# Feed-forward part of a fused layer: half-block order on all engines, eight banks, three result tiles, token mixing moved from GpSimd to ScalarE

### What does this kernel compute?

```python
def attn(x, W):                        # x: (8, 2048, 1024), W: (2048, 1024)
    kv = x @ W.T
    K, V = kv[..., :1024], kv[..., 1024:]
    scores = einsum('bqd,bkd->bqk', x, K) + causal_mask
    return x + einsum('bqk,bkd->bqd', softmax(scores), V)

def ffn(x, W_r, W_k, W_v, mu_r, mu_k):
    x_prev = x shifted by one token, zeros first
    xr = mu_r * x + (1 - mu_r) * x_prev
    xk = mu_k * x + (1 - mu_k) * x_prev
    r = sigmoid(xr @ W_r.T)
    k = square(relu(xk @ W_k.T))
    return r * (k @ W_v.T)

x = layernorm(x + attn(x, W))
x = layernorm(x + ffn(x, ...))
```

### What does the change do?

The feed-forward part gets one order by half blocks on VectorE, ScalarE, GpSimd and SyncE: in each half block the two next units are taken, one after the first quarter and one after the second. From product 14 on the banks take turns by eight (the two that the attention's transposes used are added). A third `OUT` tile is laid over the fifth staging tile, and the mixed units use the four others in turn; their loads are issued up to four units ahead. GpSimd's `change` is gone: ScalarE multiplies the token by mu (`scale`), and VectorE adds (1 - mu) times the token before, with 1 - mu made once. The weight halves of the next stage are loaded one by one between the stores, where they were loaded in bursts at the end of a block.

```diff
-    OUT = [at(f"OUT{i}", [128, 512], F32, o) for i, o in enumerate([oD + 6 * KB, oD + 8 * KB])]
+    OUT = [at(f"OUT{i}", [128, 512], F32, o) for i, o in enumerate([oD + 6 * KB, oD + 8 * KB, oST + 4 * STG_B])]
...
+    BANKS8 = (4, 5, 2, 3, 6, 7, 0, 1)
     def bank(n, k):
-        return PS[BANKS[(7 * n + ORDER_P.index(k)) % 6]]
+        t = 7 * n + ORDER_P.index(k)
+        return PS[BANKS[t % 6] if t < 14 else BANKS8[(t - 14) % 8]]
...
# GpSimd
-        def change(x):
-            pair_free(gp.wait_ge, x)
-            for e, n in enumerate(range(*N[f"m{x}"])):
-                st = STG[n % NST]
-                gp.wait_ge(ld_st[n % NST], 16 * (n // NST + 1))
-                gp.tensor_tensor(tp(x)[:, e * 512:(e + 1) * 512], st[:, 1:513], st[:, 0:512],
-                                 op=ALU.subtract).then_inc(g_d, 1)
# ScalarE
+        def scale(x):
+            mu = MUK if x < 16 else MUR
+            pair_free(sc.wait_ge, x)
+            for e, n in enumerate(range(*N[f"m{x}"])):
+                cc = x % 4 + 4 * (1 - e)
+                landed(sc.wait_ge, n)
+                sc.activation(out=tp(x)[:, e * 512:(e + 1) * 512], in_=STG[PLACE[n]][:, 1:513],
+                              func=AF.Identity, scale=mu[:, cc:cc + 1]).then_inc(a_mx, 1)
# VectorE, mix
-                ve.wait_ge(g_d, 2 * x + e + 1)
-                ve.scalar_tensor_tensor(t, t, mu[:, cc:cc + 1], STG[n % NST][:, 0:512],
+                ve.wait_ge(a_mx, 2 * x + e + 1)
+                ve.scalar_tensor_tensor(t, STG[PLACE[n]][:, 0:512], mu1[:, cc:cc + 1], t,
                                         op0=ALU.mult, op1=ALU.add).then_inc(v_mx, 1)
# VectorE, the order of the feed-forward part (before: one list for block 0, one for 1 to 7, one for 8 to 11)
+        for b in range(12):
+            for u in range(2):
+                n, k, y = 2 * b + u, 4 * u, 4 * b + 4 + 2 * u
+                quarter(b, k)
...
+                if y < 48:
+                    low_unit(y)
+                u2(n)
+                if y + 2 < 32:
+                    mix(y + 2)
+                u3(n)
...
+                quarter(b, k + 1)
+                u4(n)
+                if y < 48:
+                    low_unit(y + 1)
+                quarter(b, k + 2)
+                if y + 3 < 32:
+                    mix(y + 3)
+                if n < 23:
+                    quarter(b, k + 3)
# SyncE, in each half block
+                def store(k):
+                    store_out(8 * b + k)
+                    if k in (0, 2, 3, 5, 6) and b % 4 < 3:
...
+                        if i < 14:
+                            load_half(s + 1, (0, 1, 4, 5, 3, 6, 2)[i // 2], i % 2, ld_w[s + 1])
...
+                if s < 2:
+                    store(4 * u)
+                    refill(y)
+                    store(4 * u + 1)
+                    store(4 * u + 2)
+                    refill(y + 1)
+                    store(4 * u + 3)
```

More of the change, by code:

```diff
@@ L131, in build_program @@
     SQ = [at(f"SQ{i}", [128, 1], F32, oM + 1264 + 4 * i) for i in range(2)]
+    MUR1 = at("MUR1", [128, NCH], F32, oM + 1272)
+    MUK1 = at("MUK1", [128, NCH], F32, oM + 1304)
     ZERO = at("ZERO", [128, 512], F32, oX)
@@ L147, in build_program @@
     ld_wg = sem("ld_wg")
-    ld_t, st_o = ([sem(f"{n}{i}") for i in range(2)] for n in ("ld_t", "st_o"))
+    ld_t = [sem(f"ld_t{i}") for i in range(2)]
+    st_o = [sem(f"st_o{i}") for i in range(3)]
     ld_r, ld_x1, st_y = ([sem(f"{n}{i}") for i in range(NROW)] for n in ("ld_r", "ld_x1", "st_y"))
@@ L165, in build_program @@
     a_st, a_p, a_pt, a_exp, a_xt = sem("a_st"), sem("a_p"), sem("a_pt"), sem("a_exp"), sem("a_xt")
-    a_w, a_ac, a_u1, a_y = sem("a_w"), sem("a_ac"), sem("a_u1"), sem("a_y")
+    a_w, a_mx, a_ac, a_u1, a_y = sem("a_w"), sem("a_mx"), sem("a_ac"), sem("a_u1"), sem("a_y")
     a_re, a_ka, a_sig = sem("a_re"), sem("a_ka"), sem("a_sig")
     a_sm, a_nm, a_sq = sem("a_sm"), sem("a_nm"), sem("a_sq")
-    g_rs, g_nb, g_d, g_s, g_add = sem("g_rs"), sem("g_nb"), sem("g_d"), sem("g_s"), sem("g_add")
+    g_rs, g_nb, g_s, g_add = sem("g_rs"), sem("g_nb"), sem("g_s"), sem("g_add")
     g_step, g_zero = sem("g_step"), sem("g_zero")
@@ L219, in build_program, with landed @@
         mixed(x)
+    PLACE, NTH, OLD, last = [], [], [], {}
+    for n in range(len(CH)):
+        i = n % NST if n < N["m0"][0] else (n - N["m0"][0]) % 4
+        PLACE.append(i)
+        OLD.append(last.get(i))
+        NTH.append(1 if OLD[n] is None else NTH[OLD[n]] + 1)
+        last[i] = n
+    def landed(wait, n):
+        wait(ld_st[PLACE[n]], 16 * NTH[n])
     n_plain = list(itertools.accumulate(1 if c[0] == "st" else 0 for c in CH))
@@ L289, in build_program, with kept @@
     BANKS = (0, 1, 2, 3, 6, 7)
+    BANKS8 = (4, 5, 2, 3, 6, 7, 0, 1)
     def bank(n, k):
-        return PS[BANKS[(7 * n + ORDER_P.index(k)) % 6]]
+        t = 7 * n + ORDER_P.index(k)
+        return PS[BANKS[t % 6] if t < 14 else BANKS8[(t - 14) % 8]]
+    def kept(wait, n):
+        for i in range(3):
+            wait(st_o[i], 16 * ((n - i + 2) // 3))
     def product_read(wait, n, k):
@@ L332, in load, with load_half @@
         def load(n):
-            if n >= NST:
-                old = CH[n - NST]
+            if OLD[n] is not None:
+                old = CH[OLD[n]]
                 if old[0] == "st":
-                    sy.wait_ge(v_st, plain(n - NST))
+                    sy.wait_ge(v_st, plain(OLD[n]))
                 elif old[0] == "m":
                     sy.wait_ge(v_mx, old[2] + 1)
-                elif n - NST == N[f"u{old[2]}"][0]:
+                elif OLD[n] == N[f"u{old[2]}"][0]:
                     store_unit(old[2])
-            dst = STG[n % NST] if CH[n][0] == "m" else STG[n % NST][:, 0:512]
-            sy.dma_start(out=dst, in_=CH[n][1]).then_inc(ld_st[n % NST], 16)
+            dst = STG[PLACE[n]] if CH[n][0] == "m" else STG[PLACE[n]][:, 0:512]
+            sy.dma_start(out=dst, in_=CH[n][1]).then_inc(ld_st[PLACE[n]], 16)
+        def load_half(s, m, h, done):
+            src = wc_d[s, h, m, :, :].rearrange("(c p) w -> p c w", p=128)
+            sy.dma_start(out=W[s][m][:, h], in_=src).then_inc(done, 16)
         def load_slot(s, m, done):
-            src = wc_d[s, :, m, :, :].rearrange("h (c p) w -> p h c w", p=128)
             for h in range(2):
-                sy.dma_start(out=W[s][m][:, h], in_=src[:, h]).then_inc(done, 16)
+                load_half(s, m, h, done)
         def load_unit(x):
@@ L369, in store_out @@
                 dst = ka_d[r0:r0 + 256, t0:t0 + 256].rearrange("(t p) s -> p t s", p=128)
-                sy.dma_start(out=dst, in_=OUT[o % 2].rearrange("p (t s) -> p t s", s=256)).then_inc(st_o[o % 2], 16)
+                sy.dma_start(out=dst, in_=OUT[o % 3].rearrange("p (t s) -> p t s", s=256)).then_inc(st_o[o % 3], 16)
             else:
@@ L373, in store_out @@
                 dst = r_d[t0 + u * 128:t0 + u * 128 + 128, j * 512:(j + 1) * 512]
-                sy.dma_start(out=dst, in_=OUT[o % 2]).then_inc(st_o[o % 2], 16)
+                sy.dma_start(out=dst, in_=OUT[o % 3]).then_inc(st_o[o % 3], 16)
         def row0(g):
@@ L385, in load_rows @@
                 sy.wait_ge(pe_m[(6, 7, 4)[g // 2]], 16)
-            for i in range(2):
-                sy.wait_ge(st_o[i], 16 * (16 + 4 * (g // 4 + 1)))
+            kept(sy.wait_ge, 40 + g // 4 * 8)
             t = row0(g)
@@ L430, in sync_program @@
             load_slot(0, m, ld_wg)
-        load_unit(5)
+        for x in (5, 6, 7):
+            load_unit(x)
         for b in range(12):
             s = b // 4
[L435 to L483, removed]
@@ new lines, in sync_program, with refill @@
+            for u in range(2):
+                y, t = 4 * b + 4 + 2 * u, 2 * (b - 8) + u
+                def refill(y):
+                    x = y + 4 if y + 4 < 32 else y + 2
+                    if 32 <= x < 48 or y + 4 < 32:
+                        if x == 8:
+                            for i in range(2):
+                                sy.wait_ge(st_xt[i], 16 * 16)
+                        if x == 32:
+                            kept(sy.wait_ge, 32)
+                        load_unit(x)
+                def store(k):
+                    store_out(8 * b + k)
+                    if k in (0, 2, 3, 5, 6) and b % 4 < 3:
+                        i = 5 * (b % 4) + (0, 2, 3, 5, 6).index(k)
+                        if i == 0 and b == 0:
+                            sy.wait_ge(pe_pv, 40)
+                            sy.wait_ge(pe_s, 40)
+                        elif i == 0:
+                            sy.wait_ge(pe_m[3], 8)
+                        if i < 14:
+                            load_half(s + 1, (0, 1, 4, 5, 3, 6, 2)[i // 2], i % 2, ld_w[s + 1])
+                    if b == 7 and 4 <= k < 7:
+                        load_rows(2 * k - 8)
+                        load_rows(2 * k - 7)
+                if s < 2:
[5 more added lines that the diff above has]
+                    store(4 * u + 3)
```

(207 more changed lines are left out.)

### What does the profiler show before the change?

The page is one execution under the profiler, slowest core; times in us unless marked ns, Lnnn a source line. Parts: engine busy times, 40 slices in busy tenths (PEclk is TensorE's granted clock), DMA queues, the critical chain, the costliest instruction groups (busy, mean ns, idle before and its releaser), DMA issues.

```text
span 1223.0 us, 18516 instructions; the slowest of 8 cores (1206.4 to 1223.0 us)
## 1 busy us (share of the span) xinstructions
PE 1166.1 (95%) x6264; PEld 614.1 (50%) x6264; DVE 624.4 (51%) x901; ACT 409.0 (33%) x673; POOL 369.4 (30%) x420
## 2 busy tenths in 40 slices
PE   7999999999999999999999989899998999789996
PEld 3444444444444555455545558788843444334442
DVE  4654453531021332355555647767667675367764
ACT  4543231411010122133322323444443333235565
POOL 0000000000000010011115527666556753358874
PEclk9999999999999999999999999999999999999998
DMA  7826535530000121456578374556533646645753
GB/s 189 216 75 198 152 98 171 155 99 23 1 35 1 53 84 33 117 161 195 168 201 240 119 221 141 140 181 182 156 104 112 215 164 175 198 170 175 239 184 143
DMA packets 105836, 173.87 MB, mean 142 GB/s; under 512 B 7952, under 2 KB 59408, under 8 KB 105744
## 3 DMA queue, kind: packets, MB, share of 16 engines
q1 hardware_dynamic: 98416, 147.00, 40.5%
q0 software_dynamic: 7328, 25.69, 6.4%
HBM read 108.18 MB, written 64.49 MB: 141 GB/s over the span
## 4 chain that ended last, share of the span: by engine, by line
PE 59%; POOL 12%; DMA 10%; issue 7%; DVE 6%; ACT 3%; SPq 1%; DVEq 0%; POOLq 0%; ACTq 0%
PE ps L637 15%; PE ps L639 15%; PE ps L638 15%; DMA r<-OUT 4%; POOL SU L542 3%; POOL SU L541 3%; PE ps L791 2%; PE ps L792 2%; PE ps L796 2%; PE ps L794 2%; PE ps L795 2%; PE ps L793 2%; POOL SU L540 2%; DVE TP L970 2%; DMA STG<-x1t 2%
## 5 line engine op out<-in xcount | busy, mean ns | idle before, releaser
L1018 DVE TENSOR_TENSOR OUT<-SN,ps 128x512 f32<-128x512 f32 x96 | 65.5, 684 | 78.8 <-DMA r<-OUT 41.6
L499 POOL DMA_DIRECT2D Z<-xtok x16 | 8.8, 553 | 301.4 <-PE ps L639 287.7
L520 POOL TENSOR_TENSOR TP<-STG 128x512 f32<-128x512 f32 x64 | 75.0, 1193 | 24.8 <-DMA STG<-x1t 13.3
L583 POOL DMA_DIRECT2D x1t<-XTS x32 | 24.6, 770 | 161.7 <-ACT XTS L1256 161.2
L1241 ACT ACTIVATE PROB<-ps,NEGM 128x512 f32<-128x512 f32 (+3 forms) x40 | 24.8, 623 | 137.0 <-DVE NEGM L922 134.4
L540 POOL TENSOR_TENSOR SU<-TP 128x256 f32<-128x256 f32 x48 | 39.3, 819 | 100.4 <-DVE TP L970 68.3
L555 POOL TENSOR_TENSOR X<-X,RR 128x512 f32<-128x512 f32 x31 | 46.8, 1518 | 33.0 <-DVE RR L1062 33.0
L509 POOL TENSOR_TENSOR RS<-VE,NEGH 128x1 f32<-128x1 f32 x32 | 18.2, 569 | 109.6 <-DVE VE L941 107.4
L919 DVE TENSOR_REDUCE MX<-ps 128x1 f32<-128x512 f32 (+3 forms) x40 | 24.5, 612 | 52.0 <-PE ps L639 49.1
L825 DVE SCALAR_TENSOR_TENSOR PT<-PT,ps 128x512 bf16<-128x512 bf16 (+3 forms) x40 | 23.2, 603 | 54.4 <-ACT PT L1249 54.4
L1018 DVE TENSOR_TENSOR SN<-SN,ps 128x512 f32<-128x512 f32 x72 | 48.8, 678 | 3.9 <-PE ps L639 3.1
(11 more groups left out here) (433 smaller groups left out, 3506.5 us busy)
## 6 DMA issues: line engine op xcount, KB each, us to landing
STG<-x1t SPq DMA_DIRECT2D x64, 256.5 KB, 5.2
STG<-x SPq DMA_DIRECT2D x56, 256.0 KB, 6.6
WA<-wc SPq DMA_DIRECT2D x28, 512.0 KB, 9.6
Z<-xtok POOLq DMA_DIRECT2D x16, 512.0 KB, 5.7
x<-Z POOLq DMA_DIRECT2D x16, 512.0 KB, 3.2
x1t<-XTS POOLq DMA_DIRECT2D x32, 256.0 KB, 4.1
ka<-OUT SPq DMA_DIRECT2D x32, 256.0 KB, 3.0
r<-OUT SPq DMA_DIRECT2D x32, 256.0 KB, 3.1
```

The costliest lines, as they stand in the source:

```text
L520: gp.tensor_tensor(tp(x)[:, e * 512:(e + 1) * 512], st[:, 1:513], st[:, 0:512], op=ALU.subtract).then_inc(g_d, 1)
L1018: ve.tensor_tensor(out, a, ps, op=ALU.add).then_inc(count, 1)
```

### How fast was the old version?

| | before |
|---|---|
| median of three runs | 1224.31 us |
| profiled execution, its own time | 1224.53 us |
| span of its slowest core (core 7) | 1223.0 us |
| TensorE matmul busy | 1166.1 us (95%) |
| VectorE busy | 624.4 us (51%) |
| ScalarE busy | 409.0 us (33%) |
| GpSimd busy | 369.4 us (30%) |
| DMA, mean over the span | 142 GB/s |

### What did the forecast say?

TensorE was taken to bound the feed-forward part, so only its idle time could be won: 14 + 4.5 - 1 = 17.5 us, taking 1224.3 to about 1207 us, with a range of 1196 to 1220.

### What happened to the run time?

Run time went down by 1.6%.

The changed kernel took 1203.56 us in the median, against 1223.15 us for the kernel before in the same comparison: 0.9844 of its time, with a 95% interval of 0.981 to 0.9878. The forecast was 1207 us.

The account below looks back on a forecast made before the run.

Parts of the forecast that it names:

- TensorE's idle time in the feed-forward part: Feed-forward part: same matmuls after the change, so the gain can come only from TensorE's idle time there, 27.6 us in all.
- The tail from the last product to the end: After the last product: this time was to stay as it is.
- the wait behind the quarters: Feed-forward part: TensorE waits 18.3 us for quarters VectorE adds into OUT, late because their OUT tile is not stored yet.
- 14 were counted: Feed-forward part: third OUT tile and eight banks were to take 14 us of TensorE's 18.3 us behind quarters.
- half of 9.3 us, 4.5: Feed-forward part: of TensorE's 4.9 us behind last low operands and 4.4 us behind partial sums, 4.5 us should go.
- the start: Start of the feed-forward part: the store queue waits earlier for the last transposed tokens, which may cost 1 us.
- "together": Feed-forward part: third OUT tile and eight banks jointly take most of the 18.3 us behind quarters, counted as 14.
- The new order was counted as a small help: Feed-forward part: units prepared earlier, evenly by half blocks, without GpSimd's 1193 ns difference, were to save 4.5 us.
- ScalarE's 64 activations: Two feed-forward stages: ScalarE takes over activations of about 0.63 us each, 40 us in all, off the path.
- The strongest way to a slower kernel: Feed-forward part: ScalarE's scale holds up quarters, stores come later, 18.3 us grow by half, about 1233 us; chance of slower 0.10.

### Why was the prediction right, and where its reasons were not?

The main cause: in the old order the work that VectorE, ScalarE, GpSimd and the stores pass round to each other took a little longer than TensorE's products, and TensorE had to wait for it. VectorE waited 56.3 us a core in the mean for the stores of its result tiles and 73.9 us for ScalarE's high parts; TensorE stood idle for 18.8 us behind the sums of quarters and for 4.8 us behind the low operands. The change took the 18.8 us to 0. In the stretch from 880 to 1040 us TensorE was busy for 150.4 to 155.0 of the 160 us on the eight cores before, and for 159.2 to 160.0 after.

Two parts of the change do this independently. With a third result tile alone in the old order, the kernel took 0.9846 (0.9767 to 0.9926, from two runs) of the time before; with the new order, the mixing on ScalarE and the spread weight loads, but two tiles and six banks, 0.9847 (0.979 to 0.9905). The whole change took 0.9844. In all three kernels TensorE waited for no other engine between 880 and 1040 us. The gains do not add, because the second remedy finds the wait already gone: each alone left 3.5 and 0.6 us of the 18.8. With the third tile alone VectorE's waits for the high parts stayed at 69.1 us, so shorter waits for stores were enough there.

Point by point:

- That TensorE's idle time in the feed-forward part is most of what there is to win held. The mean span of the eight cores fell by 20.3 us, 1214.05 to 1193.75. TensorE's waits from 700 us on fell by 16.8 us of these (27.2 to 10.4, the last rows of the attention and the small ones included). The tail from the last product to the end stayed at 11.1 to 11.2 us. The other 3.5 us go, as far as the slowest cores show it, with the products themselves: the same 6264 matmuls were busy for 1166.1 us before and 1161.7 us after. What shortened them no run took apart.
- That the wait behind the quarters stems from the stores is half of the matter. With a third tile alone VectorE's waits for stores fell from 56.3 to 21.7 us, and TensorE's wait went with them. But with the new order and two tiles VectorE still waited 30.2 us for stores, and TensorE's wait was gone as well.
- The sum came out nearly right because its errors cancel, and that is luck. By the lists of the slowest cores the quarters gave 18.3 us where 14 were counted; partial sums and low operands were to give half of 9.3 us, 4.5, and gave 2.4; the start was to cost 1 us and cost 2.6 (TensorE's wait for the last rows of the attention, 4.2 to 6.8 us). Together that is 18.1 us, against the 17.5 us of the forecast and 19.6 us measured. Of the 3.4 us between 1207 and 1203.56, 1.2 come from the kernel before: the forecast started from 1224.3 us, and it took 1223.15 us in the comparison.
- Of the 9.3 us, the 4.4 us behind the partial sums went altogether; the wait behind the low operands stayed (4.8 to 4.4 us in the mean of the cores). It now comes mainly where the second block of the third stage begins, near 1070 to 1080 us, about 3 of the 4.4 us: on one core the whole 5.3 us is a single wait there.
- That the tile and the eight banks "together" would bring it is the step that failed as a reason. Eight banks alone, in the old order, gave 0.9991 (0.9961 to 1.002). TensorE's wait behind the quarters fell there to 2.1 us, and its wait for the low operands rose from 4.8 to 18.7 us: the same time in another place. TensorE could run two products further ahead, but VectorE, which both reads the banks and makes the next operands, was as late as before (55.4 us for stores, 9.9 us in hand for TensorE). The reading that fits is that more banks help where a reader is late now and then, and that here it was late on average.
- The new order was counted as a small help, with the 4.5 us. Together with the mixing on ScalarE and the spread loads it is a whole remedy. It cut VectorE's waits for ScalarE's high parts from 73.9 us to 7.6 us, and so VectorE came to wait 106.4 us for TensorE instead of 8.8, with the two old result tiles. That is more slack than with the tile in the old order, where VectorE waited 19.7 us for TensorE, but the ratio was the same: TensorE's waits from 700 us on were 13.1 and 10.5 us, and slack beyond what removes them brings nothing.
- ScalarE's 64 activations were rightly held to be off the path: they cost 0.714 us each, somewhat over the 0.63 counted, and TensorE's waits behind quarters are gone with them in place. (The row taken for the sigmoid's price is that of the relu, 626 ns; the sigmoid took 629.) The strongest way to a slower kernel, ScalarE's scaling holding up the finishing of quarters, was not seen: on the slowest cores ScalarE's own waits for quarters became shorter (36.7 to 32.7 us before the relus and 67.0 to 48.6 before the sigmoids).

Moving the difference from GpSimd to ScalarE is not needed for the waits behind quarters: with the new order and GpSimd's difference these were 0 as well. What changed was the price of VectorE's mix. With GpSimd's difference it took 1083 ns, against 749 ns with ScalarE's scaling. The Trainium skill, page "SBUF — State Buffer", section "SBUF: two separate sides", states that a VectorE operation with two SBUF inputs and a GpSimd operation that reads SBUF exclude each other on a shared pair of ports; the mix has two SBUF inputs, and the 1083 ns, beside a GpSimd that makes the differences, and 749 ns agree with it.

A store of a result tile landed in 2.5 to 3.3 us in the median of its kind in the kernels before and after (slowest cores); VectorE's longest wait for one before was 7.7 us on any core. The kernel issues a store only when ScalarE has finished the quarter, and single stores took up to 13.1 us to land. The Trainium skill, page "DMA: Bandwidth & Descriptors", section "Anatomy of one DMA — SWDGE (gpsimd) path", puts most of the fixed time of a transfer down to the confirmation of the write; these stores are issued by SyncE and not by GpSimd, and no run here splits their time.

Open: how much of the new order's gain needs the mixing on ScalarE (with GpSimd's difference two runs took 1211.06 and 1213.18 us, without an interval, and TensorE waited 11.9 us a core for the last rows of the attention, against 5.5 us with ScalarE's mixing), and what the spread weight loads bring, which no run took alone. Whether the whole change is faster than the third tile alone is not shown: the intervals overlap.

### What carries over to other kernels?

Follow the chain of waits through the stretch before reading the busy shares: where it runs round the helper engines and not through the engine that is 94% busy, look at the helpers. It shows where to look, and not yet what sets the pace: with the third tile alone it still ran round the helpers on four of eight cores, while TensorE waited for nothing in that stretch. Ask which waits of the busy engine a remedy takes away, and whether others grow in their place, as with the eight banks (18.8 to 3.2 us behind the sums of quarters, 4.8 to 18.7 us behind the low operands). Where the helpers are late on average, a deeper queue in front of them only moves the wait. What helped here was to take a long wait out of their round (a third result tile of 2 KB per partition, so that a store is waited for less) or to order their work evenly. When a change bundles several remedies for one wait, do not add up their gains; try the cheapest alone.

### What was not expected of the hardware?

VectorE's mix was slower while GpSimd had more to do: 128x512 in fp32 took 1008 to 1015 ns before and 748 to 749 ns after in the stretch from 780 to 1040 us (slowest cores), and 1083 ns with the new order and GpSimd's difference. The operation itself did not become cheaper: the shortest single mix of the kernel before took 739 ns on that core. VectorE's sum of a quarter, which has one input in PSUM, did not change, 684 and 683 ns. The move to ScalarE thus shortened VectorE's part too, by a quarter, though VectorE does as many mixes as before.
